# A mixture of experts and a spectral block on one core: loads, router and lookup tables of the preparation in another order, tile 0 turned by TensorE

## The edit

- Loads: the small constant block has a semaphore of its own (`k`), and the large one (`k_early`) is issued once x has landed. w2 (1152 KB) is issued after the fourth inversion and the moves of tile 1, not in the preparation; its space holds the second buffers of the one-hot tables until then.
- Group norm: VectorE takes three of the four images (two before).
- Tokens: ScalarE squares them (VectorE before) into four buffers. Top 2, ranks and positions follow each other on VectorE with one fold between; TensorE does the ranking matmuls inside the first pair of experts. The scaling by the token's standard deviation is half VectorE's, half ScalarE's.
- One-hot tables: two buffers for rows and numbers, neither in `turn`, so none waits for the stored hoods; ScalarE multiplies by the part number.
- The natural weights of two pairs are buffered, not of one.
- High and low parts of two further row blocks of each expert's weight: ScalarE makes all eight high parts, GpSimd three low parts, VectorE five. The target indices are computed after tile 0.
- Tile 0: TensorE transposes the gathered rows itself, with no move; warm-up matmuls of no use to the result stand around its waits. Tanh of the router weights comes after the tiles.

```diff
@@ -249,6 +247,14 @@
         w2_sb = sb("w2_sb", [128, E, J, C])
+        w2_words = w2_sb[:, :, :, :].rearrange("p e j c -> p (e j c)")
+        hot_rows_sb, hot_nums_sb = (
+            [v.bitcast(BF16).rearrange(how, **dims) for v in (here, late)]
+            for here, late, how, dims in (
+                (arena[:, sq_at:sq_at + 64 * HOT], w2_words[:, 0:64 * HOT], "p (n r) -> p n r", dict(r=128)),
+                (arena[:, last_whole:last_whole + HOT * TILES], w2_words[:, 64 * HOT:(64 + TILES) * HOT],
+                 "p (n v t) -> p n v t", dict(v=2, t=TILES))))
...
@@ -272,11 +278,8 @@
-        hot_rows_sb = [v.bitcast(BF16).rearrange("p (n r) -> p n r", r=128)
-                       for v in (arena[:, sq_at:sq_at + 64 * W], turn[:, 0:64 * W])]
-        def hot_row(q):
-            return hot_rows_sb[q // 2][:, q % 2 * HOT:(q % 2 + 1) * HOT, :]
+        slot_p, slot_n, slot_f, slot_k, slot_s, slot_dump = (
+            part(turn, 2 * 2 * KS * 128 + at_hid + INNER + 160 + n * TILES, [TILES]) for n in range(6))
         hood_r = part(hood_parts, 0, [2, 2 * KS, 128])
...
@@ -454,14 +457,14 @@
                 sp.dma_start(x0_sb[:, at], x[:, at]).then_inc(ld[f"x{q}"], 16)
-            sp.dma_start(k_sb[:, :], const[:, SPECTRAL * 128:SORTING * 128]).then_inc(ld["const"], 16)
+            sp.dma_start(k_sb[:, :], const[:, SPECTRAL * 128:SORTING * 128]).then_inc(ld["k"], 16)
+            sp.wait_ge(ld[f"x{XL - 1}"], 16)
             sp.dma_start(k_early[:, :], const[:, SORTING * 128:]).then_inc(ld["const"], 16)
...
                     sp.dma_start(w1_sb[h][rows, :], w1[rows, h * E // 2 * INNER:(h + 1) * E // 2 * INNER]).then_inc(ld_w1[h], 16)
-            sp.dma_start(w2_sb[:, :, :, :], w2).then_inc(ld["w2"], 16)
             sp.dma_start(b2_sb[:, :, :].rearrange("p e c -> p (e c)"), b2.to_broadcast([128, E * C])).then_inc(ld["b2"], 16)
@@ -482,15 +485,18 @@
                 sp.wait_ge(gathered[t % SLOT], 16 * (t // SLOT + 1))
-                if t < TURN:
-                    sp.wait_ge(fold_ready, E * J - 3 + 2 * t)
-                    sp.wait_ge(filled, N_FILLED - 1 + t)
+                if t <= TURN:
+                    sp.wait_ge(fold_ready, E * J)
+                    sp.wait_ge(filled, N_FILLED)
                 else:
                     sp.wait_ge(hood_turned, t - 1)
-                for a in range(QUART if t else QUART // 2):
+                for a in range(QUART):
                     sp.dma_start(*quarter(t, a)).then_inc(moved[t % TURN], 16)
-            for t in range(TILES):
+            move(1)
+            sp.wait_ge(slot_ready, INVERT)
+            sp.dma_start(w2_sb[:, :, :, :], w2).then_inc(ld["w2"], 16)
+            for t in range(2, TILES):
                 move(t)
...
@@ -551,24 +558,31 @@
+                at = i % 2 * J * CO + s // 2 * CO
...
-                                   nat_sb[:, s // 2 * CO:(s // 2 + 1) * CO].unsqueeze(1).to_broadcast([128, TAPS, CO]),
+                                   nat_sb[:, at:at + CO].unsqueeze(1).to_broadcast([128, TAPS, CO]),
...
+            def next_low_of(e):
+                pool.wait_ge(next_high_act, e + 1)
+                pool.tensor_tensor(wt_next_low[:, e, 0:NEXT, :], wt[:, e, 0:NEXT, :], wt_next_high[:, e, :, :],
+                                   ALU.subtract).then_inc(next_low, 1)
...
+            for e in range(SPLIT_POOL - 1):
+                next_low_of(e)
...
-                if t >= SLOT:
-                    pool.wait_ge(moved[(t - SLOT) % TURN], 16 * QUART * ((t - SLOT) // TURN + 1))
+                if t == SLOT:
+                    pool.wait_ge(hood_turned, 1)
+                elif t > SLOT:
+                    pool.wait_ge(moved[(t - SLOT) % TURN], 16 * QUART * ((t - SLOT) // TURN + (t - SLOT) % TURN))
...
@@ -659,9 +677,9 @@
                 act.wait_ge(nat_pool, i + 1)
-                if i:
-                    act.wait_ge(wef_pooled, i * J)
-                act.activation(nat_sb[:, :], ps[:, 3, 0:J * CO], ACT.Copy).then_inc(nat_copied, 1)
+                if i >= 2:
+                    act.wait_ge(wef_pooled, (i - 1) * J)
+                act.activation(nat_sb[:, i % 2 * J * CO:(i % 2 + 1) * J * CO], ps[:, 3, 0:J * CO], ACT.Copy).then_inc(nat_copied, 1)
...
@@ -678,6 +696,9 @@
                 act.activation(xt[:, 1 + g * GW:1 + (g + 1) * GW, 0:C], tok[:, :, 0:C], ACT.Copy)
+                if g >= SQUARES:
+                    act.wait_ge(tok_summed, g - SQUARES + 1)
+                act.activation(part(sq, g % SQUARES * GW * C, [GW, C]), tok[:, :, 0:C], ACT.Square)
                 act.activation(lg[:, g * GW:(g + 1) * GW, :], tok[:, :, C:C + E], ACT.Copy).then_inc(tok_copied, 1)
@@ -694,6 +715,12 @@
                         act.activation(tsd[:, :], tvar[:, :], ACT.Sqrt).then_inc(tsd_out, 1)
+                    if (i, s) in ((0, CHUNKS - 1), (1, 0)):
+                        act.wait_ge(trstd_ready, 1)
+                        for w in range(W // 2 + i * W // 4, W // 2 + (i + 1) * W // 4):
+                            last = act.activation(xt[:, 1 + w, 0:C], xt[:, 1 + w, 0:C], ACT.Identity, scale=trstd[:, w:w + 1])
+                        if i:
+                            last.then_inc(xt_ready, 1)
                     n = nth(i, s)[0]
...
@@ -702,37 +729,41 @@
-                    if n == E * J - 1:
-                        act.wait_ge(wt_copied, (E - 1) * J)
-                        next_high_of(E - 2)
+                    if s == CHUNKS - 2 and i + 1 < PAIRS:
+                        copy_natural(i + 1)
+                    if n + 1 in INVERT_BEFORE[:-1]:
+                        number_parts(INVERT_BEFORE.index(n + 1))
...
-                if i + 1 < PAIRS:
-                    copy_natural(i + 1)
+            def number_parts(q):
+                act.wait_ge(hot_paired, q + 1)
+                v = hot_nums_sb[q % 2][:, :, 0, :]
+                act.activation(v, v, ACT.Copy, scale=cst_col(PART_NO)).then_inc(hot_ready, 1)
+            def next_high_of(e):
+                act.activation(wt_next_high[:, e, :, :], wt[:, e, 0:NEXT, :], ACT.Copy).then_inc(next_high_act, 1)
...
-            act.wait_ge(gap_ready, 1)
-            act.activation(tw[:, 1, :], gap[:, :], ACT.Tanh, scale=0.5).then_inc(tanh_ready, 1)
+            act.wait_ge(row_ready, 1)
+            two_experts(PAIRS - 1, range(1))
+            act.wait_ge(nat_dve, E * J // 2)
+            act.wait_ge(nat_pool, PAIRS)
+            act.wait_ge(k_halved, 2)
+            two_experts(PAIRS - 1, range(1, J))
+            act.wait_ge(slot_ready, J)
+            two_experts(PAIRS - 1, range(J, CHUNKS))
+            number_parts(INVERT - 1)
+            act.wait_ge(hot_ready, INVERT)
+            act.wait_ge(beyond_ready, 1)
+            act.wait_ge(wef_pooled, E * J // 2)
+            act.wait_ge(fold_ready, E * J)
+            for e in range(E - 1):
+                next_high_of(e)
+            act.wait_ge(whole_copied, WHOLE_DVE)
+            next_high_of(E - 1)
...
-            def next_high_of(e):
-                act.activation(wt_next_high[:, e, :, :], wt[:, e, 0:NEXT, :], ACT.Copy).then_inc(next_high_act, 1)
-            act.wait_ge(row_ready, 1)
-            two_experts(PAIRS - 1, range(J))
-            act.wait_ge(nat_dve, E * J // 2)
-            act.wait_ge(nat_pool, PAIRS)
-            act.wait_ge(tanh_ready, 1)
-            for e in range(SPLIT_FIRST):
-                next_high_of(e)
-            act.wait_ge(slot_ready, INVERT)
-            two_experts(PAIRS - 1, range(J, CHUNKS))
-            act.wait_ge(whole_copied, WHOLE_DVE)
-            next_high_of(E - 1)
...
@@ -748,11 +779,6 @@
-            act.wait_ge(gathered[0], 16)
-            act.wait_ge(fold_ready, E * J - 3)
-            act.wait_ge(filled, N_FILLED - 1)
-            for a in range(QUART // 2, QUART):
-                act.dma_start(*quarter(0, a)).then_inc(moved[0], 16)
             for t in range(HEAD):
...
@@ -871,8 +904,10 @@
-            pe.wait_ge(ld["const"], 2 * 16)
+            pe.wait_ge(ld["k"], 16)
+            keep_warm(6, 2)
             group_norm(0)
+            keep_warm(6, 2)
...
@@ -939,42 +974,49 @@
                         invert(INVERT_BEFORE.index(nth(i, s)[0]))
+                    if i == 0 and s == CHUNKS - 2:
+                        sum_columns()
+                        rank_chosen()
                     fold(i, s, nth(i, s)[0] - 1 if s else None)
...
                         natural(i, 4).then_inc(nat_dve, 1)
-                    if s == 4 and i + 1 < PAIRS:
-                        first_naturals(i + 1)
+                    if s == 3 and i + 1 < PAIRS:
+                        pool_naturals(i + 1)
+                        natural(i + 1, 0).then_inc(nat_dve, 1)
+                    if s == 5 and i + 1 < PAIRS:
+                        natural(i + 1, 2).then_inc(nat_dve, 1)
                 low((i + 1) * CHUNKS - 1)
...
                 for n in range(HOT):
```

(216 more changed lines are left out.)

57 lines of the change are left out of this document (32 added, 25 removed).

## The program it belongs to

```python
x = x + experts(group_norm(x))           # layer 0
x = x + spectral_conv(group_norm(x))     # layer 1

# experts(x): 8 experts, the top 2 of each token, INNER = 384
logits = einsum('bchw,ec->behw', x, wg) + bg
vals, idx = top_k(softmax(logits), 2)
tw = vals / vals.sum()
for each expert e:
    xn = (x - mean_c) / sqrt(var_c + 1e-5) * ln_g[e] + ln_b[e]
    h = conv1x1(xn, w1[e]) + b1[e]
    h = depthwise3x3(h, dw[e]) + bdw[e]
    out[e] = conv1x1(gelu(h), w2[e]) + b2[e]
result = sum over the two chosen experts of tw * out[e]
```

## The kernel as it stood

| | before |
|---|---|
| median of three runs | 566.83 us (564.59 to 567.74) |
| the profiled execution | 565.96 us, its span 564.1 us |
| busy, share of the span | PE 86%, DVE 71%, POOL 38%, ACT 36% |
| mean granted TensorE clock | 0.944 |
| chain that ended last | PE 71%, DVE 14%, DMA 7% |

### Its profile

The page is one execution under the profiler, slowest core; times in us unless marked ns, Lnnn a source line. Parts: engine busy times, 40 slices in busy tenths (PEclk is TensorE's granted clock), DMA queues, the critical chain, the costliest instruction groups (busy, mean ns, idle before and its releaser), DMA issues.

```text
span 564.1 us, 10124 instructions
## 1 busy us (share of the span) xinstructions
PE 485.9 (86%) x2778; PEld 428.8 (76%) x2779; DVE 401.4 (71%) x620; ACT 200.7 (36%) x484; POOL 214.0 (38%) x242
## 2 busy tenths in 40 slices
PE   0777284649999999999999999999999996888786
PEld 0766284449999999999999999999999983475643
DVE  4898969957777777777777777777777742945754
ACT  0466255513333333333333323333333314234244
POOL 0413416213444334343334444444444228974000
PEclk9999787559999999999999999999999999889899
DMA  8500780467876767666666666666666438100003
GB/s 226 173 1 1 157 183 2 122 166 174 223 213 198 203 194 203 200 199 202 195 205 202 198 190 199 202 201 192 204 200 200 122 92 289 47 1 0 1 0 112
DMA packets 58256, 85.89 MB, mean 152 GB/s; under 512 B 8388, under 2 KB 49476, under 8 KB 58006
## 3 DMA queue, kind: packets, MB, share of 16 engines
q1 hardware_dynamic: 49252, 50.06, 31.9%
q0 software_dynamic: 7952, 35.23, 21.5%
q10 hardware_dynamic: 1026, 0.28, 0.3%
HBM read 42.84 MB, written 10.13 MB: 94 GB/s over the span
## 4 chain that ended last, share of the span: by engine, by line
PE 71%; DVE 14%; DMA 7%; ACT 3%; issue 3%; POOL 1%; SPq 1%; DVEq 0%; ACTq 0%
PE ps L865 65%; PE ps L985 4%; DMA hoods<-turn 4%; DMA k_early<-in_const 2%; DVE stats L1218 1%; DVE turn L1349 1%; PE ps L928 1%; SPq L481 1%; DVE whole_parts L1420 1%; PE ps L1185 1%; DVE hood L1501 1%; DMA hood<-hood 1%; DVE tail L1497 1%; DVE tail L1511 1%; POOL tail_rest L608 1%
## 5 line engine op out<-in xcount | busy, mean ns | idle before, releaser
L865 PE MATMUL ps<-wt_parts,hood_parts 128*128 x852 | 186.1, 354 | 9.5 <-DVE hood_parts L1469 9.2
L865 PEld LDWEIGHTS ps<-wt_parts,hood_parts 128*128 128x128 f32 x852 | 144.4, 191 | 11.0 <-issue 10.3
L1453 DVE STREAM_TRANSPOSE ps<-hood 128x896 f32<-128x896 f32 x71 | 130.0, 1832 | 10.4 <-DMA hood<-hood 5.2
L577 POOL DMA_INDIRECT mixed<-loop_sb,dst_idx x71 | 70.0, 986 | 175.7 <-DVE loop_sb L1459 171.7
L743 ACT ACTIVATE loop_sb<-ps 128x384 f32<-128x384 f32 x71 | 34.9, 491 | 220.8 <-PE ps L865 220.8
L1463 DVE COPY loop_sb<-ps 128x384 f32<-128x384 f32 x71 | 39.5, 557 | 67.3 <-PE ps L985 67.2
L865 PEld LDWEIGHTS ps<-w_sb,loop_sb 128*128 128x128 f32 x426 | 58.6, 191 | 19.6 <-issue 1.0
L865 PE MATMUL ps<-wt_high,hood_parts 128*128 x284 | 72.8, 338 | 0.0
L572 POOL DMA_INDIRECT hood<-hoods,src_idx x48 | 46.8, 976 | 36.4 <-DMA hood<-hood 18.0
L865 PE MATMUL ps<-w_sb,loop_sb 128*128 x426 | 57.2, 270 | 0.7 <-DVE loop_sb L1463 0.7
L865 PE MATMUL ps<-wt_whole,loop_sb 128*128 x142 | 57.3, 484 | 0.0
(11 more groups left out here) (247 smaller groups left out, 651.3 us busy)
## 6 DMA issues: line engine op xcount, KB each, us to landing
hood<-hood SPq DMA_DIRECT2D x190, 112.0 KB
hood<-loop_sb SPq DMA_DIRECT2D x92, 112.0 KB
hoods<-turn SPq DMA_DIRECT2D x4, 1164.0 KB, 17.0
tail<-mixed SPq DMA_DIRECT2D x8, 384.0 KB, 5.8
arena<-in_x SPq DMA_DIRECT2D x4, 384.0 KB, 6.4
w_sb<-in_w SPq DMA_DIRECT2D x1, 1152.0 KB, 15.4
hood<-in_x SPq DMA_DIRECT2D x1, 1152.0 KB, 7.5
out<-hood SPq DMA_DIRECT2D x6, 192.0 KB, 2.1
```

The lines of the kernel that those rows point to most:

```text
L577: pool.indirect_dma_start(mixed[:, :], bass.IndirectOffsetOnAxis(ap=dst_idx[:, t:t + 1], axis=0), res[:, t % RING, :], None).then_inc(scat ...
L865: return pe.matmul(o, lhsT, rhs, start=first, stop=last, **more)
L1453: dve.transpose(turned.rearrange("p (k i t) -> p t k i", k=KC, t=QUART), quarters_sb[s % TURN].rearrange("p (t j k) -> p t k j", t=QUART, ...
```

## Measured

Change in run time: +0.64%.

The kernel after took 569.9 us in the median (566.0 to 574.5) against 566.2 us before (twenty runs of each, side by side): a ratio of 1.0064, interval 1.0044 to 1.0083. It is slower by 0.6%, where 3.5% less had been forecast.

The account below looks back on a forecast made before the run. The prediction took the preparation's single VectorE chain to set the first expert matmul: index at 90 us plus about 10 gives near 100 instead of 120.57, net 20 us saved, so 547 us, range 540 to 556.

Parts of the forecast that it names:

- `chosen` 3 us earlier, the positions 12 us earlier, near 50 us: Start of the VectorE chain: `chosen` about 3 us earlier than 43.9 us, the numbers of rows about 12 us earlier.
- From there 36 us of VectorE's work to the index, 86 us, and 90 with some allowance for ScalarE: Row numbers to source index, 41 us before: index at 86 us, taken as 90 because ScalarE carries more.
- part numbers leave VectorE, 6 us less: Row numbers to source index: multiplying the tables by part numbers goes to ScalarE, taking about 6 us off VectorE.
- The work itself: VectorE's work from row numbers to index: part numbers (about 6 us) leave, three folds and half a scaling (about 6) come.
- 10 us from the index to the first matmul: Source index to tile 0's first expert matmul: about 10 us instead of 17, without eight splits, TensorE turning tile 0.
- w2 behind the first gathers, 3 us of stall: First tiles: w2's load, queued behind the first gathers and ahead of tile 2's moves, priced at 3 us of stall.
- The warm-up matmuls give back some of the 3 us of tile 0's slow clock: Tile 0: warm-up matmuls recover some of the 3 us lost to a slow clock (7.43 against 4.46 us).
- net of 20 us: Whole kernel: first matmul near 100 us saves 20 us, still 20 net after warm-up gain and w2's stall.
- The way to slower: Preparation: balanced engines chain their waits and w2 blocks the moves for its full 15 us, about 571 us; slower 0.02.

## Looking back

### Why the prediction was wrong

The forecast was 547 us: the first expert matmul 20 us earlier, at 100 us, nearly all of it kept. Measured: 569.9 us, 3.7 slower than before (ratio 1.0064, 1.0044 to 1.0083). The main cause has two halves. The source index came 3.4 us later than before the change (106.9 against 103.5 us) instead of 13.5 us earlier, because VectorE's way from the positions to the index took 56 us where it had taken 41: 15 us of waits for TensorE, itself held by ScalarE's passes, and 41 us of its own work, against 6 and 35 before. And tile 0's early start (115.0 against 120.6 us) was lost at once, as TensorE then stood idle 10.4 us, until tile 1's gathered windows and then w2 had arrived, and ran tile 1 on the slow clock. With the four part-number passes put back from ScalarE to VectorE alone the kernel took 564.1 us; with w2's load alone issued earlier it took 566.1 us; with both 562.5 us. No run removed the 15.5 us from there to the forecast.

- *`chosen` 3 us earlier, the positions 12 us earlier, near 50 us.* Right: 40.8 against 43.9 us, and 50.5 against 62.2.
- *From there 36 us of VectorE's work to the index, 86 us, and 90 with some allowance for ScalarE.* This is the step that failed, by 17 us. The forecast had summed VectorE's own work and allowed 4 us for waits, where the path runs through three engines in turn: of the 56.4 us VectorE was busy for 41.2 and idle for 15.3, 14.7 of it in five waits for TensorE between 74 and 104 us, and the last table, ready at 92.9 us, was inverted only from 101.4. So 11 us of the miss are waits. A fold goes TensorE, ScalarE, TensorE, ScalarE; each table's pass on ScalarE stood in that string and made TensorE wait 1.8 to 2.7 us before each inversion, 8.9 us in all, and TensorE's weight product, from which VectorE forms its next fold, stands behind these folds and inversions. The passes on VectorE instead, its waits fell to 2.3 us, the index came 4.5 us earlier although VectorE had 7.8 us more to do, and the time fell by 5.8 us. The term "part numbers leave VectorE, 6 us less" thus had the wrong sign. Moving the fourth inversion ahead of the last two folds gave nothing (571.8 us, folds and parts later), nor did moving half of the tokens' scaling back to VectorE (569.0 us).
- *The work itself* was sized 5 us too low. It lacked copies that came to VectorE (two of 0.56 us and one of 0.70), and five passes took longer than the same kind elsewhere: one over 128x1136 elements 2.80 us where three others took 1.34, a scalar pass over 128x71 1.84 us where it had taken 0.19 before; in the kernel before fewer passes were so long. Each of the five ran beside an instruction of GpSimd (the 2.80 us from 68.4 us beside a fold at 68.4, the 1.84 us from 104.1 beside a low part at 102.3 to 105.9); no run took GpSimd's work away from them.
- *10 us from the index to the first matmul.* Tile 0 was better than that: 8.0 us, with the transposes on TensorE. But it was the wrong tile to ask for. Tile 1 still goes through gather, move and VectorE's transpose, a term that the forecast put at nothing: 18 us from the index to its first matmul with nothing else in the way (102.7 to 120.7 us with the part numbers on VectorE and w2 issued first, 562.5 us), as tile 0 took 17 us before. One tile of TensorE's work, 4 us, fills that gap only in part; 5 us or more of idle time remain in every kernel in which tile 0 goes the new way.
- *w2 behind the first gathers, 3 us of stall.* The mechanism was right, and the size near: with w2 out of the way the idle 10.4 us became 5.7, so w2's own part was 4.7, and the rest was tile 1's way, which stood in no term. The load stood on SyncE behind the wait for tile 1's gather, so it was issued at 116.8 us although its space was free at 103.5, and beside the moves and gathers it took 11.2 us to land; issued at 103.4 it took 5.6. The Trainium skill says in "DMA: Bandwidth & Descriptors", Anatomy of one DMA, a section on transfers issued by GpSimd, that DMA engines do not wait on semaphores and that any wait happens on the issuing sequencer before dispatch. This load was issued by SyncE, and the trace agrees: w2 waited 13 us behind another transfer's wait.
- *The warm-up matmuls give back some of the 3 us of tile 0's slow clock.* Right, and worthless. From 104 to 121 us the granted clock was 0.98 of full speed, nearly all of it at 2.4 GHz, where before it was 0.50, at 1.2 GHz, and tile 0's first 12 matmuls took 2.38 us against 4.20. After the idle 10.4 us the clock was back at the lower level, and tile 1 paid: 2.29 us for six matmuls that take 1.30, and 5.8 us for a stretch that takes 4.46; from the start of tile 1 to the point of equal pace 8.7 us passed, against 6.3 before. In the Trainium skill, "TensorE: Matmul & The Clock Gate", HAM oscillation, a wait for a DMA sends the engine back to the slow clock; so it did here. The forecast's net of 20 us also let this gain cancel w2's 3 us in full, though it had called it only a part of 3 us.
- *The way to slower.* The prediction gave 2 in 100 to 571 us, by engines that chain their waits and w2 blocking the moves for its full 15 us. The outcome was of that kind, but not by the links it named: the scaling on ScalarE cost nothing that can be seen, TensorE's wait for the part-number passes did, and w2 held TensorE and not the moves, which landed 6.0 us after the last was issued, against 5.2 with w2 out of the way.

From the point of equal pace the kernel after was 5.4 us behind; the end of its profiled span was 3.5 us behind. In the tail the chains run over other engines (GpSimd's tables before, the last scatter and its load after), and no run took that apart.

### What to carry to other kernels

When work is moved to an idle engine, ask first whether that engine is a link of the chain: ScalarE was busy only 71% of the time from 40 us to the index, and yet four passes of 1.3 us on it cost 5.8 us, because each stood between two others' waits. Sum along the chain, engine after engine, and not one engine's work. A shortcut for the first tile is worth no more than the second tile allows; follow the second one's path before counting the gain. A load whose space becomes free late should be the first thing behind that release on its queue, and not behind another transfer's wait.

### What the runs showed of the hardware that was not expected

- The same 1152 KB landed in 15.4 us among the first loads, in 10.2 to 11.2 us when issued at 116.6 to 118.4 us beside the moves of tiles 1 to 3, in 7.2 us when issued at 112.1 in the kernel with the part numbers on VectorE, and in 5.1 to 5.6 us when issued right after the fourth inversion, before any gather.
- The last of tile 1's moves landed 4.8 to 6.0 us after its issue with w2 issued right behind it (four kernels), and 5.0 to 5.2 us with w2 long landed (three).
- The granted clock had fallen after shorter waits than 10.4 us too: behind 5.0 to 5.8 us of idle TensorE, in four kernels, tile 1's first six matmuls took 2.28 or 2.29 us, as behind 10.4, against 1.30 later in the loop.
- From w2's landing to the matmuls that waited for it 1.5 us passed, in all four kernels in which w2 came last.
- VectorE's pass over 128x1136 bf16 elements (part numbers) took 0.53 us twice and 1.93 us twice in one kernel. The two slow ones, from 71.29 and 83.06 us, began within 0.05 us of a fold's multiplication on GpSimd (1.65 us each); beside the two fast ones GpSimd stood idle.
